# Four steps per loop body in place of two, in the mixer loop of a Mamba and mixture-of-experts block on one core

## The chip, the cores and the metric

The kernel runs on one core of a Trainium2 chip, as one program with one launch. The metric is the time of the launch on the device in microseconds (us); the median of several runs counts. The core has five engines, each with an instruction stream of its own: TensorE (PE, its weight loads PEld), VectorE (DVE), ScalarE (ACT), GpSimd (POOL) and SyncE (SP, which issues DMAs). They wait for each other through semaphores.

## The reference

```python
mod = (_silu(c) @ wmod)                      # six modulation vectors per sequence
h = _layernorm(x) * (1 + ca) + sa
x = x + ga * mixer(h)                        # 4 Mamba-2 layers, then an RMS norm
h = _layernorm(x) * (1 + cb) + sb
x = x + gb * ffn(h)                          # shared expert + top-2 of 8 experts

# one Mamba-2 layer of the mixer (D_MODEL 128, D_INNER 256, 8 heads, D_STATE 128)
zxbcdt = rmsnorm(h) @ Wi                     # z, xBC, dt
conv = cb + sum(xp[:, k:k+L, :] * cw[:, k] for k in range(4))
xBC = silu(conv); dt = softplus(dt + dtb)
hs_t = hs_{t-1} * exp(dt_t * A) + dt_t * x_t (outer) B_t
y_t = hs_t . C_t + D * x_t
h = h + (rmsnorm(y * silu(z)) * gw) @ Wo
```

x is 8 sequences of 512 tokens by 128 channels, all in float32. The recurrence over time is computed in chunks of 128 tokens with matmuls. The feed-forward part has hidden size 512.

## The kernel before

The work of the mixer is cut into STEPS = 4 layers x 8 sequences = 32 steps; step k does layer k // 8 of sequence k % 8. On every engine the function `body(k, odd, A, B, C, N)` issues its instructions of one step. Three steps overlap in it: part A works on step k (projections, the convolution taps, the decays), part B on step j = k - 1 (products within chunks, states between chunks, the output before the gate), part C on step k - 2 (norm, output projection, the addition to the residual). N prepares the norm of step k + 1.

The first three steps and the last three are written out. The steps between (k = 3 to 30) run in a loop of the engine's own (`Fori`, with a counter in a register and a compare-and-branch at the end), and before the change a body of that loop has two steps, an odd one (`odd` = 1) and an even one. The argument `odd` picks between two halves of a buffer, and k, a register, goes into the values that semaphores are waited for, into offsets of parameters and into addresses. Each such value costs the engine's sequencer a register instruction (REGISTER_ALU, or ISA where several are fused; FUSED_REGOPS in the profile). TensorE, ScalarE and VectorE have one loop of 14 iterations (`steps`). SyncE and GpSimd also load and split the expert weights on the side (W = "up" for k = 3 to 10, "down" for k = 11 to 18), and have three loops one after another, of 4, 4 and 6 iterations (`steps_with_weights`). There is no barrier at the end of an iteration: the engines are coupled through the semaphores of the body alone.

Lines of the body that are spoken of later:
- VectorE: the taps of the convolution (L1350 the first, L1354 the others), the product of decay and causal scores into M (L1370), the selection of the last column into `spend` (L1383, from `p2`, which GpSimd writes), the copy of the first chunk state (L1447, once a step, in part B), and `ti` (L1470), the body's last instruction.
- TensorE: the projections (L494, which wait for the taps that read the same bank before, and L667 for the two early ones).
- ScalarE: the decay exponentials (L951), an activation table load at the start of each step (L973), and the early tap (L942), its last instruction of a step.
- GpSimd: the two halves of a split of the expert weights (L1665, L1667; only in its first two loops), the addition to the residual (L1671), `own` (L1656), `yt` and `y2` (L1679, L1683).

After the mixer loop follow routing, the scatter of tokens to slots and the experts, all written out without a loop on the engines.

Of the kernel before, what the change touches and what calls it, by code (L numbers as in the profile page):

```python
# [21 lines left out]
NE, HE = 8, 512  # L22
STEPS = NL * NB
# [37 lines left out]
def build(nc, x, w_in, w_out, par, cst, c_t, wmod, par2, w1, w2, out):  # L61
    ctx = ExitStack()
    with ctx:
# [160 lines left out]
        ra_in = [sem(f"ra{b}_in") for b in range(NB)]  # L224
        fin_sum, fin_gb, fin_o = sem("fin_sum"), sem("fin_gb"), sem("fin_o")

        def pairs_of_steps(eng, body, first, last, **kw):

            with eng.Fori(first // 2, last // 2) as i:
                for odd in (1, 0):  # L230
                    k = eng.snap(2 * i + (2 - odd))
                    body(k, odd, A=True, B=True, C=True, N=True, **kw)

        def steps(eng, body):


            body(0, 0, A=True, B=False, C=False, N=True)
            body(1, 1, A=True, B=True, C=False, N=True)
            body(2, 0, A=True, B=True, C=True, N=True)
            pairs_of_steps(eng, body, 3, STEPS - 1)  # L240
            body(STEPS - 1, 1, A=True, B=True, C=True, N=False)
            body(STEPS, 0, A=False, B=True, C=True, N=False)
            body(STEPS + 1, 1, A=False, B=False, C=True, N=False)

        def steps_with_weights(eng, body):


            body(0, 0, A=True, B=False, C=False, N=True)
            body(1, 1, A=True, B=True, C=False, N=True, W="shared")
            body(2, 0, A=True, B=True, C=True, N=True, W="shared")  # L250
            pairs_of_steps(eng, body, 3, 3 + NE, W="up")
            pairs_of_steps(eng, body, 3 + NE, 3 + 2 * NE, W="down")
            pairs_of_steps(eng, body, 3 + 2 * NE, STEPS - 1)
            body(STEPS - 1, 1, A=True, B=True, C=True, N=False)
            body(STEPS, 0, A=False, B=True, C=True, N=False)
            body(STEPS + 1, 1, A=False, B=False, C=True, N=False)
# [20 lines left out]
        def _(sp):  # L277
# [26 lines left out]
            def body(k, odd, A, B, C, N, W=None):  # L304
# [36 lines left out]
                if W == "up" or W == "down":  # L341
# [4 lines left out]
                    for half in range(2):  # L346
                        slot = sp.snap((k - 3) * 2048 + half * 1024)
                        sp.dma_start(XS[bass.ds(slot, 1024), :].rearrange("(p n) d -> p (n d)", p=P),
                                     PADT[:, :]).then_inc(pad_out, 16)

            steps_with_weights(sp, body)


# [52 lines left out]
        def _(pe):  # L406
# [372 lines left out]
            def expert(i):  # L779
# [3 lines left out]
                for t in range(HT):  # L783
# [14 lines left out]
                    if t == 2 and i + 1 < NT:  # L798
                        turn_slots(i + 1)

            steps(pe, body)
            turn_tokens(0)
            for n in range(NB):
# [13 lines left out]
        def _(act):  # L817
# [351 lines left out]

            early_tap(0)  # L1170
            steps(act, body)
            act.wait_ge(hup, NB + STEPS)
            put_tokens(0)
# [13 lines left out]
        def _(dve):  # L1187
# [382 lines left out]
            def expert(i):  # L1570

                q = NB + i
                for t in range(HT):
# [4 lines left out]
                    if t == 2 and i + 1 < NT:  # L1578
                        low_slots(i + 1)

            steps(dve, body)
            dve.wait_ge(hup, NB + STEPS)
            stt(out=utb[:, :], in0=CST[:, K_MASK:K_MASK + P], scalar=0.0, in1=ident, op0=ALU.is_ge, op1=ALU.subtract).then_inc(setup_v, 1)
# [22 lines left out]
        def _(pool):  # L1606
# [10 lines left out]
            def body(k, odd, A, B, C, N, W=None):  # L1617
# [57 lines left out]
                if B:  # L1675

                    for t in range(2):
# [5 lines left out]
                        tt(y2[t][:, :], yt[t][:, :], zs[:, bass.ds((j % 2) * 2 * L + t * L, L)], ALU.mult).then_inc(fin_p, 1)  # L1683

            steps_with_weights(pool, body)

            exact = dict(allow_small_or_imprecise_dtypes=True)
# [119 lines left out]
```

## Time and profile before

| | us |
|---|---|
| median of 3 runs | 1163.69 (1159.37 to 1164.06) |
| profiled execution | 1162.99 |
| its span, first to last instruction | 1161.0 |
| mixer loop on VectorE, first branch-back to last branch | 146.3 to 751.8 |

The profile is of one execution. Its times count from the span's start. A row of the timeline gives an instruction's start, its duration, engine, line, operation and what it writes and reads; in brackets stands the idle time of the engine before it and what ended that, where "issue" means that the engine waited for nothing that the profile shows. Names ending in q (DVEq, ACTq) are the engine's sequencer, which handles branches and registers. The DMA part lists queues by number; two of them carry instructions.

### The profile page before, as it was taken

What the parts mean: (1) busy time and instruction counts of PE and PEld (TensorE: products, weight loads), DVE (VectorE), ACT (ScalarE), POOL (GpSimd) and SP (SyncE); (2) the same over time, 40 slices, a digit from 0 to 9 for tenths busy, and PEclk for the clock granted to TensorE, in tenths of its full rate; (3) what the DMA queues carried; (4) which work ended last, traced back from release to release, by engine and by line L of the source; (5) the groups of instructions that cost most, each with busy time, mean ns of one, the idle gap of its engine ahead of it and who ended that gap; (6) DMA issues with size and microseconds to landing.
All of it is one profiled execution on the core that took longest, in us unless ns stands there. A gap on an engine that the chain in (4) does not pass through costs nothing.

```text
span 1161.0 us, 25184 instructions
## 1 busy us (share of the span) xinstructions
PE 993.7 (86%) x6136; PEld 559.7 (48%) x6136; DVE 977.1 (84%) x1801; ACT 884.2 (76%) x1724; POOL 676.3 (58%) x853
## 2 busy tenths in 40 slices
PE   5799999999899999999999999985788767999980
PEld 4244544445444444454445444542444445777760
DVE  6779999999999999999999998974778775888865
ACT  5688999999899999999999999984556534655640
POOL 0267577766776677656655765672244551666661
PEclk9789999999999999999999999998888888999995
DMA  5111242224222432210001000100000115676638
GB/s 141 34 34 33 89 156 86 88 87 153 91 86 87 142 102 86 78 32 22 22 23 31 22 22 23 27 7 1 19 28 28 37 33 180 223 232 226 223 116 217
DMA packets 85584, 97.84 MB, mean 84 GB/s; under 512 B 20698, under 2 KB 65888, under 8 KB 85536
## 3 DMA queue, kind: packets, MB, share of 16 engines
q1 hardware_dynamic: 80544, 88.83, 24.2%
q0 software_dynamic: 4992, 8.48, 2.2%
q8 instruction: 18, 0.29, 0.1%
q14 instruction: 30, 0.25, 0.1%
HBM read 59.67 MB, written 37.83 MB: 84 GB/s over the span
## 4 chain that ended last, share of the span: by engine, by line
PE 35%; DVE 26%; issue 18%; ACT 6%; POOL 3%; DVEq 2%; DMA 1%; ACTq 0%; SPq 0%; POOLq 0%
DVE cv L1354 9%; PE bank L494 4%; PE bank L562 4%; PE bank L681 2%; PE bank L667 2%; DVE M L1370 2%; PE bank L683 2%; PE bank L682 2%; DVE cv L1350 2%; PE bank L619 2%; PE bank L693 2%; PE bank L695 2%; PE bank L692 2%; PE bank L658 2%; PE bank L640 2%
## 5 line engine op out<-in xcount | busy, mean ns | idle before, releaser
L1354 DVE SCALAR_TENSOR_TENSOR cv<-bank,PAR,cv 128x511 f32<-128x511 f32 (+2 forms) x384 | 274.1, 742 | 15.7 <-ACT cv L963 2.8
L1370 DVE SCALAR_TENSOR_TENSOR M<-E,bank 128x512 f32<-128x512 f32 x256 | 168.3, 678 | 20.7 <-ACT E L951 11.4
L1679 POOL TENSOR_TENSOR yt<-yt,ti 128x384 f32<-128x384 f32 x64 | 64.0, 1000 | 203.6 <-DVE ti L1470 203.6
L494 PE MATMUL bank<-hn,WA 128*128 128x512 f32 x256 | 144.9, 649 | 41.0 <-DVE cv L1354 40.6
L951 ACT ACTIVATE E<-bank 128x512 f32<-128x512 f32 x256 | 149.0, 595 | 31.9 <-DVE M L1370 30.1
L1710 POOL DMA_INDIRECT RS<-y,XR x92 | 98.8, 1074 | 78.7 <-DVE y L1567 55.4
L1703 POOL DMA_INDIRECT XS<-stage,IDX x64 | 65.9, 1029 | 79.2 <-DVE run L1329 62.1
L1101 ACT ACTIVATE hr<-bank,W1B 128x512 f32<-128x512 f32 x92 | 63.4, 689 | 56.7 <-PE bank L683 49.8
L562 PE MATMUL bank<-M,dtx 128*32 128x128 f32 x2048 | 82.9, 279 | 15.6 <-DVE o_sb L1389 15.1
L494 PEld LDWEIGHTS bank<-hn,WA 128*128 128x128 f32 x256 | 40.6, 194 | 111.9 <-issue 74.0
L1497 DVE TENSOR_TENSOR hL<-hr,hH 128x512 fp32r<-128x512 f32 x124 | 87.1, 702 | 4.3
L1683 POOL TENSOR_TENSOR y<-yt,zs 128x512 f32<-128x512 f32 x64 | 81.6, 1274 | 9.8 <-POOL yt L1679 7.0
L1656 POOL TENSOR_TENSOR own<-p,selb 128x512 bf16<-128x512 bf16 x64 | 72.7, 1157 | 15.5 <-PE bank L548 15.5
L1630 POOL TENSOR_TENSOR dtx<-xtok,DTW 128x256 f32<-128x256 f32 x128 | 80.6, 630 | 1.0 <-ACT xtok L971 1.0
L562 PEld LDWEIGHTS bank<-M,dtx 128*32 128x32 f32 x2048 | 49.2, 109 | 59.5 <-issue 53.2
L1495 DVE CAST hH<-hr 128x512 fp32r<-128x512 f32 x124 | 54.3, 438 | 25.6 <-ACT hr L1101 12.1
L1082 ACT ACTIVATE xbc<-cv 128x512 f32<-128x512 f32 x128 | 72.9, 619 | 0.0
L667 PE MATMUL bank<-hn,WA 128*128 128x512 f32 x128 | 65.2, 632 | 1.4 <-ACT zs L1086 0.8
L542 PE MATMUL bank<-nselb,PC 32*128 32x512 bf16 x256 | 61.3, 388 | 0.3 <-ACT E L951 0.2
L1635 POOL TENSOR_TENSOR xw<-xtok,DTW 128x256 f32<-128x256 f32 x96 | 60.9, 634 | 0.0
L971 ACT ACTIVATE xtok<-bank 128x384 f32<-128x384 f32 x128 | 56.2, 508 | 2.5 <-PE bank L527 2.4
L658 PEld LDWEIGHTS bank<-xbc,S 128*128 128x128 f32 x384 | 47.6, 191 | 17.8 <-DVE S L1457 13.6
(245 smaller groups left out, 2633.8 us busy)
## 6 DMA issues: line engine op xcount, KB each, us to landing
XS<-PADT SPq DMA_DIRECT2D x32, 520.0 KB, 4.3
WA<-w_in SPq DMA_DIRECT2D x192, 64.0 KB, 1.8
W1B<-WD SPq DMA_DIRECT2D x23, 514.0 KB
W2B<-WD SPq DMA_DIRECT2D x23, 512.5 KB
WD<-WS SPq DMA_DIRECT2D x16, 512.0 KB, 2.7
XR<-XS SPq DMA_DIRECT2D x23, 260.0 KB
RW<-w_in SPq DMA_DIRECT2D x18, 256.0 KB, 4.4
WO_raw<-w_out SPq DMA_DIRECT2D x32, 128.0 KB, 3.6
```

The source lines that it names most:

```text
L494: mm(bank[t % 2][:, :], WA[t][:, :], hn[:, :], start=True, stop=True).then_inc(pj_mm, 1)
L562: ins = mm(bank[6 + hh // 4][q:q + 32, c * CH:(c + 1) * CH], dtx[c][:, hh * HD:(hh + 1) * HD], M[2 * (hh // 4) + c % 2][:, (hh % 4) * CH:( ...
L667: mm(bank[t][:, :], WA[t][:, :], hn[:, :], start=True, stop=True).then_inc(pj_mm, 1)
L951: f(E[i % 2][:, :], bank[2 + i % 2][:, :], ACT.Exp).then_inc(e_a, 1)
L1082: f(conv_rows(t, odd), cv[t][:, :], ACT.Silu).then_inc(silu_a, 1)
L1354: stt(out=cv[t][:, s:L], in0=src[:, 0:L - s], scalar=PAR[:, bass.ds(cw + 3 - s, 1)], in1=cv[t][:, s:L], op0=ALU.mult, op1=ALU.add).then_in ...
L1370: stt(out=M[i % 4][:, :].rearrange("p (n t) -> p n t", n=4), in0=E[i % 2][:, :].rearrange("p (n t) -> p n t", n=4), scalar=1.0, in1=bank[5 ...
L1497: tt(hL[t][:, :], hr[t][:, :], hH[t][:, :].bitcast(F32), ALU.subtract).then_inc(hl_v, 1)
L1630: tt(dtx[c][:, :].rearrange("p (h d) -> p h d", h=NH), xv, DTW[:, 32 * c:32 * c + NH].unsqueeze(2).to_broadcast([P, NH, HD]), ALU.mult).th ...
L1656: tt(own[:, g * 512:(g + 1) * 512].rearrange("p (h t) -> p h t", h=4), p2[:, :].unsqueeze(1).to_broadcast([P, 4, CH]), selb[:, g * 512:(g ...
L1683: tt(y2[t][:, :], yt[t][:, :], zs[:, bass.ds((j % 2) * 2 * L + t * L, L)], ALU.mult).then_inc(fin_p, 1)
L1710: nc.gpsimd.indirect_dma_start(RS[:, :], bass.IndirectOffsetOnAxis(ap=XR[i % XD][:, (c + 1) * ROW - 1:(c + 1) * ROW].bitcast(I32), axis=0) ...
```

## The change

The helper that writes a loop body now issues four steps per iteration, with k = 4i + 3, 4i + 4, 4i + 5 and 4i + 6, in place of two. The counts divide evenly: 7 iterations on TensorE, ScalarE and VectorE, and 2, 2 and 3 on SyncE and GpSimd. No instruction of a step is changed, and neither are the steps written out before and after.

```diff
-        def pairs_of_steps(eng, body, first, last, **kw):
-
-            with eng.Fori(first // 2, last // 2) as i:
-                for odd in (1, 0):
-                    k = eng.snap(2 * i + (2 - odd))
-                    body(k, odd, A=True, B=True, C=True, N=True, **kw)
+        def fours_of_steps(eng, body, first, last, **kw):
+
+            with eng.Fori(first // 4, last // 4) as i:
+                for n in range(4):
+                    k = eng.snap(4 * i + (3 + n))
+                    body(k, (3 + n) % 2, A=True, B=True, C=True, N=True, **kw)
...
-            pairs_of_steps(eng, body, 3, STEPS - 1)
+            fours_of_steps(eng, body, 3, STEPS - 1)
...
-            pairs_of_steps(eng, body, 3, 3 + NE, W="up")
-            pairs_of_steps(eng, body, 3 + NE, 3 + 2 * NE, W="down")
-            pairs_of_steps(eng, body, 3 + 2 * NE, STEPS - 1)
+            fours_of_steps(eng, body, 3, 3 + NE, W="up")
+            fours_of_steps(eng, body, 3 + NE, 3 + 2 * NE, W="down")
+            fours_of_steps(eng, body, 3 + 2 * NE, STEPS - 1)
```

In the built program the loop bodies have, in instructions, before and now: VectorE 184 and 364, ScalarE 218 and 426, TensorE 283 and 559 (a float32 matmul counted once), GpSimd 98 and 190 (its third loop 88 and 170), SyncE 79 and 153 (62 and 122).

VectorE after the second step of a body, before the change (`ti` is the step's last result; the taps that follow the branch are those of step 31, outside the loop):

```order
L1470 TENSOR_TENSOR ti<-bank,E_0 128x384
L1470 TENSOR_TENSOR ti<-bank,E_1 128x384
L229 REGISTER_ALU
L229 COMPARE_AND_BRANCH
L1350 TENSOR_SCALAR cv<-bank,PAR 128x512
```

The same place now:

```order
L1470 TENSOR_TENSOR ti<-bank,E_0 128x384
L1470 TENSOR_TENSOR ti<-bank,E_1 128x384
L58 REGISTER_ALU x2
L1350 ISA
L1350 TENSOR_SCALAR cv<-bank,PAR 128x512
L58 ISA
```

The third step's taps stand where the branch stood; the branch comes two steps later.

ScalarE at the same place, before (the early tap L942 is the step's last instruction):

```order
L942 ISA
L942 ACTIVATE cv<-bank,PAR 128x512
L229 REGISTER_ALU
L229 COMPARE_AND_BRANCH
L973 ACT_TABLE_LOAD
```

And now:

```order
L942 ISA
L942 ACTIVATE cv<-bank,PAR 128x512
L973 ACT_TABLE_LOAD
L979 ISA
L979 ACTIVATE ax<-bank,PAR 128x128
```

Here too the table load of the third step follows at once, and the branch stands behind the fourth.

## Rows read from the trace of the kernel before

**Rows 1.** The page: busy time, share of the span, instructions
```profile
PE 993.7 (86%) x6136; PEld 559.7 (48%) x6136; DVE 977.1 (84%) x1801; ACT 884.2 (76%) x1724; POOL 676.3 (58%) x853
PE 35%; DVE 26%; issue 18%; ACT 6%; POOL 3%; DVEq 2%; DMA 1%; ACTq 0%; SPq 0%; POOLq 0%
```
**Rows 2.** Line L229, the loop's branch: count, duration ns min/median/max, first and last start
```profile
L229 ACTq COMPARE_BRANCH  x14: 40/45/45, 145.4 to 750.9; - x14
...
L229 DVEq COMPARE_BRANCH  x14: 55/68/74, 146.3 to 751.8; - x14
```
**Rows 3.** Timeline, VectorE, first tap of steps 22 and 23: start, duration
```profile
544.04 0.80 DVE L1350 TENSOR_SCALAR cv<-bank,PAR 128x512 f32<-128x512 f32 x1
...
567.42 0.81 DVE L1350 TENSOR_SCALAR cv<-bank,PAR 128x512 f32<-128x512 f32 x1 [0.40 <-issue]
```
**Rows 4.** Line L1350: what ended VectorE's idle time before it (us, times)
```profile
  issue: 5.3, 13
```
**Rows 5.** Timeline, TensorE and ScalarE in step 21, behind a branch back
```profile
525.09 1.12 PE L494 MATMUL bank<-hn,WA 128*128 128x512 f32 x2 [1.12 <-DVE cv L1354]
...
527.29 0.60 ACT L951 ACTIVATE E<-bank 128x512 f32<-128x512 f32 x1 [1.22 <-DVE M L1370]
```
**Rows 6.** Timeline, VectorE, L1447 in steps 13, 14, 15 and 21, 22, 23
```profile
353.18 0.42 DVE L1447 COPY S<-bank 128x256 f32<-128x256 f32 x1
...
376.04 0.43 DVE L1447 COPY S<-bank 128x256 f32<-128x256 f32 x1
...
400.00 0.43 DVE L1447 COPY S<-bank 128x256 f32<-128x256 f32 x1
...
539.31 0.42 DVE L1447 COPY S<-bank 128x256 f32<-128x256 f32 x1
...
562.21 0.42 DVE L1447 COPY S<-bank 128x256 f32<-128x256 f32 x1
...
585.63 0.42 DVE L1447 COPY S<-bank 128x256 f32<-128x256 f32 x1
```
**Rows 7.** Timeline, VectorE's L1383 and GpSimd beside it, steps 13, 14 and 21
```profile
347.46 1.28 POOL L1671 TENSOR_TENSOR h<-h,o_sb 128x512 f32 x1
347.80 0.98 DVE L1383 TENSOR_SCALAR spend<-CST,p 128x32 bf16<-128x32 f32 x1
...
370.34 1.27 POOL L1667 TENSOR_TENSOR WS<-RW,WS 128x512 fp32r<-128x512 f32 x1
...
371.15 0.49 DVE L1383 TENSOR_SCALAR spend<-CST,p 128x32 bf16<-128x32 f32 x1
...
534.46 0.23 DVE L1383 TENSOR_SCALAR spend<-CST,p 128x32 bf16<-128x32 f32 x1
```
**Rows 8.** Instruction queues: whole span, then 0 to 150 us, then 755 to 1161
```profile
q8 instruction: 18, 0.29, 0.1%
q14 instruction: 30, 0.25, 0.1%
...
q8 instruction: 6, 0.10, 0.3%
q14 instruction: 8, 0.07, 0.2%
...
q8 instruction: 12, 0.20, 0.2%
q14 instruction: 18, 0.15, 0.1%
```
**Rows 9.** DMA issues: KB each, median us from issue to landing
```profile
WA<-w_in SPq DMA_DIRECT2D x192, 64.0 KB, 1.8
...
WD<-PAR SPq DMA_DIRECT2D x1, 4.0 KB, 3.8
```
**Rows 10.** Busy time of PE, PEld, DVE, ACT, POOL in one step's stretch
```profile
535.20:558.10 22.90, 21.60 (x161) 11.10 (x153) 21.19 (x37) 21.37 (x46) 14.64 (x21) 1.00 0.09 25
```

## The prediction

> **What bounds the kernel now.** I read the page first, then the rows of the loop's branch, then the same instruction in step after step. The page says that no engine is alone the bound: TensorE and VectorE are each busy for about 85% of the span and the chain passes between them [rows 1]. So I looked for what the chain does where the changed code acts, at the end of a loop body. Every engine runs the mixer loop 14 times, each time with one compare-and-branch [rows 2]; 13 of them jump back (k = 5, 7, ... 29 begin behind a jump), the last falls through.
>
> Is a jump paid for? On VectorE the first instruction of a step, the tap of L1350, starts without idle time inside a body (544.04) and 0.40 us late behind a jump (567.42) [rows 3]; the group over all steps has 13 such idle times, 5.3 us together, 0.41 each, put down to "issue" [rows 4]: VectorE waits for its own sequencer, which must pass the branch and compute the registers of L1350 anew. And the idle time is on the path: TensorE stands in front of the second projection (L494) until those taps are done, 1.12 us in the step behind a jump [rows 5]; ScalarE waits 1.22 us in that step before its third decay exponential for the VectorE product that follows the taps [rows 5]. So nothing downstream absorbs a late tap.
>
> The size of it is read from a late instruction that runs once a step, the copy of L1447. In the last stretch (k = 21, 22, 23) it starts at 539.31, 562.21 and 585.63: 22.90 us for the step without a jump, 23.42 with one, 0.52 us apart. In the stretch in which expert weights are split (k = 13, 14, 15) it starts at 353.18, 376.04 and 400.00: 22.86 and 23.96, 1.10 apart [rows 6]. The second half us has a cause of its own. VectorE's L1383 takes 0.23 us when GpSimd is idle beside it (534.46), 0.49 when it meets the end of GpSimd's L1667 (371.15 to 371.64; L1667 ends at 371.61) and 0.98 when it comes just after L1671 has begun (347.80 to 348.78; L1671 runs from 347.46 to 348.74) [rows 7]. Behind a jump VectorE is half a us later against GpSimd, so it misses the gap between the two GpSimd instructions and waits for a whole one. Without a jump it doesn't.
>
> **The change part by part.** The steps, their order and their waits are the same; a body has four steps, so there are 7 iterations and 6 jumps back (into k = 7, 11, 15, 19, 23, 27), and 7 jumps go: into k = 5, 9, 13, 17 (in the stretch with weights) and 21, 25, 29.
> - Removed jumps: 4 x 1.10 + 3 x 0.52 = 4.4 + 1.6 = 6.0 us. What is late next without them? The 22.9 us step itself, which the trace shows for every second step; two steps without a jump in a row are not shown. In the first stretch VectorE reaches L1383 0.46 us before L1667 ends [rows 7], and a step that follows another without a jump has the same distance give or take 0.15, so it stays on the good side. I take the whole 6.0; its bounds are 3.6 (only 7 x 0.52, if the GpSimd wait comes back) and 6.5.
> - Branches of SyncE and GpSimd: the second has 6 us of idle time a step in front of L1679 and the first runs ahead; nothing.
> - The six jumps that stay: each now goes back over a body twice as long, and this decides the sign. The program's counts of instructions in a body are 184 to 364 on VectorE, 218 to 426 on ScalarE, 98 to 190 on GpSimd. How code reaches the engines shows in the two instruction queues. The page has 18 packets in q8 and 30 in q14; 6 and 8 of them fall before 150 us, 12 and 18 after 755 us [rows 8]. So in q8 nothing, and in q14 four packets only, move in the 600 us of the loop: the code of a body is fetched once and 13 repetitions are free. After the loop VectorE, ScalarE, GpSimd and SyncE have 864, 654, 369 and 423 instructions, 2310 in 18 packets: 128 instructions of 64 bytes, 8 KB, a packet. TensorE's are of 16 KB (0.20 MB in 12).
> - In pieces of 128, ScalarE's 218 instructions touch two or three pieces; since packets come ahead of need (the code after the loop runs without a stall at each packet), one more is on board: three or four pieces are certainly held. Its 426 instructions touch at least four, five with the one ahead. VectorE's 364 touch three only if the body begins in the first 20 instructions of a piece, else four, five with the one ahead. If four is what these engines hold, the piece with the loop's head is overwritten when its last piece begins, and each of the six jumps waits for a fetch, on both engines.
> - Price of such a fetch: the trace has none. Lower end: the weight loads WA of 64 KB, 1.8 us from issue to landing in the median. Upper end: a single small transfer, 3.8 us (4 KB) [rows 9]. [...] VectorE's fetch lies wholly on the path (its idle time behind a jump already is); ScalarE jumps 0.9 us earlier and has its 1.22 us [rows 5], so its fetch hides beside VectorE's. 6 x 2.5 = 15.0 us, between 10.8 and 22.8.
>
> [...] Rows 8 show a TensorE body that stays on board; a step of it has some 155 weight loads and as many matmuls [rows 10], so a body of two has over 600 instructions, at 256 a packet three to four pieces of 16 KB, with nothing fetched again. [...]
>
> **The sum.** The profiled execution took 1162.99 us, for a span of 1161.0 with 2 us around it; the median of the three runs is 1163.69, 0.7 above. 1163.0 - 6.0 + 15.0 = 1172.0 us.
>
> **The rivals.**
> - All bodies stay on board (the engines hold five pieces or more). Then only the removed jumps count: 1163.0 - 6.0 = 1157.0, faster, from 1156.5 to 1159.4. For it: 600 us of loop without one refetch, and TensorE demonstrably holds a body of three to four larger pieces. Against it: the need rises from three pieces to five, and no row shows that VectorE or ScalarE hold more than three. It decides as soon as capacity is five.
> - Only ScalarE's head is lost (VectorE's body happens to lie in three pieces). ScalarE's 2.5 us less its 1.22 of slack is 1.3 a jump, 7.7 in six: 1163.0 - 6.0 + 7.7 = 1164.7, no change that can be told.
> - The fetch costs no more than 1.8 us or is partly under VectorE's last instructions: 1163.0 - 6.0 + 10.8 = 1167.8. That is the low end of my forecast, which reaches from 1167.8 to 1179.8.
>
> **How the numbers follow.** The forecast has 0.50, the resident code 0.36, ScalarE alone 0.14. About 0.5%, 5.8 us, is what can be told from no change. Of the forecast's 0.50, 0.06 lies below 1169.5 (fetch under 2.1 us) and is "same", 0.44 slower. The resident case sits on the bound of 1157.9: 0.20 faster, 0.16 same. The third case gives 0.13 same and 0.01 slower. Together faster 0.20, same 0.35, slower 0.45. The range goes from 1156.5, to hold the resident case, to 1178; the forecast's own is 1167.8 to 1179.8.
>
> **What would show it.** The branch's group must have 7 executions an engine, and L1350 6 idle times behind a jump. Right: these are about 2.9 us each instead of 0.41, and the instruction queue q14 has packets all through 150 to 755 us, about nine or ten an iteration for the two engines. Wrong: no packets there, and idle times still of 0.41; then the resident case holds and steps without a jump are 22.9 us. If the steps of the first stretch without a jump are nearer to 23.4, the GpSimd wait at L1383 came back. If packets come and the idle times stay small, fetches are ahead of the jumps and my price is wrong, not the count. TensorE's L494 in the step behind a jump should wait about 1.1 us in the resident case and about 3.6 in mine.

## The result and the profile after

The changed kernel takes 1182.53 us in the median of six runs, the kernel before 1161.53 us over its six: a ratio of 1.0177, 95% interval 1.0147 to 1.0207. (One run of the changed kernel, 1241.41 us at a mean granted clock of 0.81, was disturbed and is left out of the ratio.) It is slower, as forecast, but by 21 us instead of 9, and outside the range.

The instruction queues, whole span and then 150 to 755 us, in answer to [rows 8]:

```profile
q14 instruction: 98, 0.80, 0.2%
q8 instruction: 21, 0.34, 0.1%
...
q14 instruction: 67, 0.55, 0.3%
q8 instruction: 3, 0.05, 0.0%
```

Before, q14 moved four packets of code between 150 and 755 us; now it moves 67, and 62 of them come after 190 us, some ten for each of the six jumps. TensorE's q8 has three there, all before 190 us, while its first pass is still under way: its body of four steps stays on board.

The branches and the idle time at L1350, in answer to [rows 2, 4]: count, duration and times, then idle us and number of times.

```profile
L229 ACTq COMPARE_BRANCH  x7: 40/45/45, 186.1 to 770.9; - x7
L229 DVEq COMPARE_BRANCH  x7: 60/73/74, 187.0 to 771.8; - x7
...
  issue: 25.1, 6
```

Seven branches are left, six of them jump back, and VectorE now stands idle for 4.18 us behind each, where it was 0.41. The timeline of one jump with weights (into step 11) and, in the last row, of one without (into step 27); in brackets the idle time before the row:

```profile
287.41 1.28 ACT L973 ACT_TABLE_LOAD   x1 [2.98 <-issue]
...
289.38 1.97 PE L527 MATMUL bank<-CST,xbc 128*128 128x128 f32 x8 [2.68 <-ACT u L980]
...
290.03 0.81 DVE L1350 TENSOR_SCALAR cv<-bank,PAR 128x512 f32<-128x512 f32 x1 [5.07 <-issue]
...
679.47 0.81 DVE L1350 TENSOR_SCALAR cv<-bank,PAR 128x512 f32<-128x512 f32 x1 [2.90 <-issue]
```

Both engines wait for code, 5.07 us on VectorE with weights and 2.90 without. TensorE stands still in front of its transposes (L527, 2.68 us) for ScalarE, and once more in front of L494 (1.48 us, at 294.00) for VectorE's taps. What this does to TensorE's clock stands in the rows below (the trace has the granted clock at two levels, 1.00 and 0.50): stretches behind four jumps of the changed kernel, and one away from a jump. Columns: stretch, length, TensorE's busy time and count, clock, DMA share, GB/s.

```profile
288.50:298.70 10.20, 7.84 (x21) 0.50 0.05 15
387.50:397.70 10.20, 8.13 (x21) 0.50 0.03 9
588.80:592.20 3.40, 3.40 (x8) 0.51 0.07 19
684.40:687.80 3.40, 3.40 (x8) 0.50 0.07 19
230.00:240.00 10.00, 10.00 (x90) 1.00 0.39 146
```

Behind every jump, the two that aren't shown included, the clock falls to the lower level, for 3.4 to 10.2 us. In the kernel before it never fell inside the loop. And the step as a whole, by the copy of L1447, in answer to [rows 6] (steps 14 to 17; the jump leads into step 15):

```profile
379.00 0.42 DVE L1447 COPY S<-bank 128x256 f32<-128x256 f32 x1
408.82 0.42 DVE L1447 COPY S<-bank 128x256 f32<-128x256 f32 x1
431.94 0.42 DVE L1447 COPY S<-bank 128x256 f32<-128x256 f32 x1
454.73 0.42 DVE L1447 COPY S<-bank 128x256 f32<-128x256 f32 x1
```

The step with a jump takes 29.82 us instead of 23.96; the three after it 23.12, 22.79 and 23.10. Without weights a step with a jump takes 26.77, instead of 23.42.

All kernels of this study are compared by one more number, the time of the loop in the profiled execution, from the start of L1350 in step 3 to its start in step 31 (28 steps): 652.2 us before, 677.2 after, 25.0 more. The rest of the program wasn't changed, but the profiled execution of the kernel before reached the loop 5 us later (99.9 us against 95.0). Its TensorE had run at a mean clock of 0.60 in an early stretch, where that of the changed kernel ran at 1.00 (the columns are those of the last table; the first row is the kernel before):

```profile
53.00:69.90 16.90, 15.10 (x67) 0.60 0.05 13
53.00:69.90 16.90, 14.37 (x113) 1.00 0.06 16
```

With these 5 us the two spans differ by 20.6 us and the loops by 25.0.

### The profile page after: what moved, and what is told of

The parts are those of the page before. It is cut to its first block, busy times and chain, and to the rows that moved or that the text cites. A ratio compares the mean times of both kernels' runs of the same rounds, so it can differ in the third digit from the quotient of the medians.

```text
span 1181.6 us, 24961 instructions
## 1 busy us (share of the span) xinstructions
PE 1008.1 (85%) x6136; PEld 566.2 (48%) x6136; DVE 968.7 (82%) x1801; ACT 885.1 (75%) x1724; POOL 677.6 (57%) x853
## 4 chain that ended last, share of the span: by engine, by line
PE 39%; DVE 22%; issue 18%; ACT 8%; POOL 3%; DVEq 2%; DMA 2%; ACTq 0%; SPq 0%; POOLq 0%
DVE cv L1354 7%; PE bank L494 5%; PE bank L562 4%; PE bank L681 3%; PE bank L667 2%; PE bank L683 2%; PE bank L682 2%; DVE M L1370 2%; DVE cv L1350 2%; PE bank L619 2%; PE bank L693 2%; PE bank L695 2%; PE bank L692 2%; PE bank L658 2%; DVE o_sb L1389 1%
## 5 line engine op out<-in xcount | busy, mean ns | idle before, releaser
L494 PE MATMUL bank<-hn,WA 128*128 128x512 f32 x256 | 145.4, 651 | 33.8 <-DVE cv L1354 33.3
L951 ACT ACTIVATE E<-bank 128x512 f32<-128x512 f32 x256 | 149.1, 596 | 32.3 <-DVE M L1370 30.3
L494 PEld LDWEIGHTS bank<-hn,WA 128*128 128x128 f32 x256 | 41.6, 195 | 103.3 <-issue 65.9
L527 PE MATMUL bank<-CST,xbc 128*128 128x128 f32 x384 | 57.7, 291 | 16.5 <-ACT u L980 16.5
L527 PEld LDWEIGHTS bank<-CST,xbc 128*128 128x128 f32 x384 | 48.4, 150 | 37.0 <-issue 18.6
```

Of the source, the lines that this page charges most:

```text
L494: mm(bank[t % 2][:, :], WA[t][:, :], hn[:, :], start=True, stop=True).then_inc(pj_mm, 1)
L527: ins = nc.tensor.transpose(bank[TURN_BANK[c]][:, n * P:(n + 1) * P], conv_rows(t, odd + 1, c * CH, CH), ident)
L951: f(E[i % 2][:, :], bank[2 + i % 2][:, :], ACT.Exp).then_inc(e_a, 1)
```

## The experiments

Theory: VectorE and ScalarE hold four pieces of 128 instructions of code. A loop body that touches four of them has its first piece overwritten by the one that is fetched ahead, and its jump back waits for a fetch. In e1 to e3 the size of a body was set for each engine by itself. How many pieces are held, and where in a piece a body begins, is my estimate from the packets (q14 moves 4 between 150 and 755 us before the change and 67 after it) and the counts of instructions; no row gives it directly, and e4 and e8 test it for VectorE. In every kernel below the helper has this form (the diffs of this section are laid out for reading), and `steps(eng, body, size)` passes the size on:

```diff
-            with eng.Fori(first // 2, last // 2) as i:
-                for odd in (1, 0):
-                    k = eng.snap(2 * i + (2 - odd))
+            with eng.Fori(first // size, last // size) as i:
+                for n in range(size):
+                    k = eng.snap(size * i + ((3 if size == 4 else 1) + n))
```

In e5 to e9 the first step of a body gets `odd` = 3 in place of 1, so that e6 can tell it; the half of a buffer is picked by `odd % 2`, so nothing else follows from it.

Lines from L234 on stand 4 lines lower in e1 to e3; in VectorE's section they stand 6 lower in e4 and e5, and where they were in e6 to e9. The kernels ran on several chips, so each ratio is against the kernel before on the same chip: its median was 1161.53 us beside the changed kernel, 1158.56 beside e1 to e4, 1160.95 beside e5 to e8 and 1159.71 beside e9. Across these groups ratios and loops are compared.

| kernel | body: VectorE, ScalarE, others | median us | ratio, 95% | loop us |
|---|---|---|---|---|
| before | 2, 2, 2 | 1161.53 | 1 | 652.2 |
| changed | 4, 4, 4 | 1182.53 | 1.0177 (1.0147 to 1.0207) | 677.2 |
| e1 | 4, 2, 2 | 1185.84 | 1.0244 (1.0227 to 1.0261) | 680.2 |
| e2 | 2, 4, 2 | 1179.32 | 1.0187 (1.0168 to 1.0205) | 673.1 |
| e3 | 2, 2, 4 | 1159.53 | 1.0015 (0.9999 to 1.0032) | 651.8 |
| e4 | 4 placed, 2, 2 | 1152.32 | 0.9944 (0.9921 to 0.9966) | 644.3 |
| e5 | 4, 4, 4, padding earlier | 1174.60 | 1.0134 (1.0107 to 1.0160) | 670.5 |
| e6 | 4, 2, TensorE 4 and kept busy | 1175.24 | 1.0138 (1.0115 to 1.0162) | 671.2 |
| e7 | all 28 steps written out | 1141.33 | 0.9831 (0.9815 to 0.9847) | 632.3 |
| e8 | 4 misplaced, 2, 2 | 1194.54 | 1.0290 (1.0273 to 1.0307) | 688.3 |
| e9 | VectorE, ScalarE written out | 1140.07 | 0.9840 (0.9823 to 0.9858) | 632.4 |

### e1: VectorE alone

```diff
-            steps(dve, body)
+            steps(dve, body, 4)
```

> Only VectorE has four steps per body; the other engines keep two. Theory (an engine holds four pieces of 128 instructions; VectorE's body of 364 touches four and the next is fetched ahead, so each of its 6 jumps waits for a fetch): nearly the whole loss comes back, about +18 us against before (1161.5 to about 1180), with about 4.2 us of idle time before L1350 at each of 6 jumps, and packets in q14 all through the loop, only VectorE's (some 5 per iteration). Rival A (ScalarE's fetch is what costs, VectorE's is hidden beside it): the seven removed jumps show alone, about 1155.5. Rival B (the longer bodies of TensorE, GpSimd or SyncE cost): also 1155.5.

Measured: 1185.84 us, 27 above the kernel before on that chip. The idle time before the first tap and the code packets from 150 to 755 us:

```profile
DVE cv L1354 <- issue: 26.1, 6, 5.3
...
q14 instruction: 34, 0.28, 0.1%
```

Six idle times of 4.35 us, and 34 packets, 30 more than before: five pieces an iteration over six iterations, the whole body and the piece behind it, again and again. Rivals A and B fall, and the loss is more than the 18 us that the theory gave. It is as large as with both engines late (loops of 680.2 and 677.2 us), so in the changed kernel the two fetches overlap (into step 11 ScalarE stands idle for 2.98 us while VectorE does for 5.07).

### e2: ScalarE alone

```diff
-            steps(act, body)
+            steps(act, body, 4)
```

> Only ScalarE has four steps per body (426 instructions, at least four pieces). Theory: its 6 fetches of 2.6 to 5.1 us lie beside 0.9 us of head start and 1.2 us of slack, so 1 to 3 us each come through, +6 to +16 us in all, 1168 to 1177; VectorE keeps its 13 idle times of 0.41 us. Rival A (ScalarE's fetch carries the loss): about 1182. Rival C (ScalarE's is hidden wholly): 1161.5, no change.

Measured: 1179.32 us, 21 above; beyond the theory's 6 to 16. The jump into step 15:

```profile
386.35 0.81 DVE L1354 TENSOR_SCALAR cv<-bank,PAR 128x512 f32<-128x512 f32 x1 [0.40 <-issue]
...
389.79 1.28 ACT L977 ACT_TABLE_LOAD   x1 [4.41 <-issue]
...
391.76 2.18 PE L531 MATMUL bank<-CST,xbc 128*128 128x128 f32 x9 [4.06 <-ACT u L984]
...
q14 instruction: 35, 0.29, 0.2%
```

(The last row is of 150 to 755 us.) VectorE is on time (0.40), ScalarE stands idle for 4.41 us, and TensorE waits 4.06 us in front of its first transposes for ScalarE's `u`: nearly all of the fetch comes through here. It does so only where weights are moved, at four jumps, with steps 3.9 to 5.1 us longer than before. At the two jumps without weights ScalarE stands idle for 1.88 and 1.66 us only, and the step is 1.7 and 0.7 us longer (25.15 and 24.13 us). Rival C falls. Rival A is right in what it says of the price (ScalarE's alone gives 21 us), wrong in that VectorE's is hidden (e1, 27 us).

### e3: the others

```diff
-            steps(pe, body)
-            steps_with_weights(sp, body)
-            steps_with_weights(pool, body)
+            steps(pe, body, 4)
+            steps_with_weights(sp, body, 4)
+            steps_with_weights(pool, body, 4)
```

> TensorE, GpSimd and SyncE have four steps per body, VectorE and ScalarE keep two. Theory: TensorE holds its longer body, GpSimd's and SyncE's touch three pieces at most, and none of their branches is on the path: within 2 us of before, 1161.5; at most single packets in q14 between 150 and 750 us beyond the four of before. Rival B (these engines' longer bodies carry the loss): 1170 to 1182.

Measured: 1159.53 us, no change, and a loop of 651.8; rival B falls. TensorE's 559 instructions (with float32 matmuls counted once) cost nothing, and its q8 has three packets from 150 to 755 us, as in the changed kernel.

### e4: VectorE's body placed on a piece's border

The same loop as in e1; only where it begins is changed.

```diff
-            nc.vector.memset(mean128[:, :], 1.0 / DM).then_inc(const_v, 1)
+            for n in range(85):
+                nc.vector.memset(mean128[:, n:n + 1], 1.0 / DM)
+            nc.vector.memset(mean128[:, 85:], 1.0 / DM).then_inc(const_v, 1)
```

> As e1 (four steps per body on VectorE alone), with 85 instructions more ahead of its loop (one-column memsets of the constant tile mean128 in place of one over those columns), so that by the packets' times its body of 364 begins about 10 instructions into a piece of 128 and touches three pieces in place of four. Theory (four pieces are held: three and the next one): no fetch in the loop, idle times before L1350 of 0.41 us at 6 jumps, and the gain of the seven removed jumps, 6.0 us: about 1155.5 to 1157. Rival D (the length of the body decides, wherever it lies, or fewer than four pieces are held): as e1, about 1180.

Measured: 1152.32 us, 6 under the kernel before and 33 under e1 on the same chip, and somewhat better than the theory's range. Idle before the first tap, code packets from 150 to 755 us, and the steps 14 to 17 (L1453 is L1447 of the kernel before):

```profile
DVE cv L1356 <- issue: 2.3, 6, 0.4
...
q14 instruction: 7, 0.06, 0.0%
...
370.54 0.42 DVE L1453 COPY S<-bank 128x256 f32<-128x256 f32 x1
394.52 0.42 DVE L1453 COPY S<-bank 128x256 f32<-128x256 f32 x1
417.31 0.42 DVE L1453 COPY S<-bank 128x256 f32<-128x256 f32 x1
440.10 0.43 DVE L1453 COPY S<-bank 128x256 f32<-128x256 f32 x1
```

Six idle times of 0.38 to 0.42 us, no refetching (seven packets in 600 us, where e1 has 34), 23.98 us with a jump and 22.79 without. Rival D falls: the same 364 instructions stay on board when they begin elsewhere, as the count of pieces says. The loop is 8.0 us shorter than before, for seven jumps removed.

### e5: the padding written earlier

SyncE issues XS<-PADT, two transfers a step, in the middle of the step instead of at its end. The changed kernel otherwise.

```diff
                     for t in range(5):
-                        next_projection(t)
+                        next_projection(t), pads(t, k, W)   # the two writes, at t == 2
...
                     sp.wait_ge(padt_p, 2)
-                    for half in range(2):
-                        slot = sp.snap((k - 3) * 2048 + half * 1024)
-                        ...
```

> The changed kernel (four steps on every engine), with SyncE's two writes of padding (520 KB each, XS<-PADT) issued after the step's third weight load instead of at the step's end, just ahead of the branch. Theory (a fetch waits behind the transfers that are in flight; with weights it took 4.3 to 5.2 us, without 2.9): at the four jumps of the stretch with weights L1350's idle time falls from 4.4 to 5.2 us towards 2.9 to 3.9, the two others stay at 2.9, and the time falls by 3 to 8 us below the changed kernel, 1174 to 1179. Rival E (the fetch's price has nothing to do with the writes; the stretch differs by GpSimd's work): 4.4 to 5.2 us as before and 1182.

Measured: 1174.60 us, ratio 1.0134 where the changed kernel has 1.0177, and a loop of 670.5, 6.7 shorter. VectorE's idle times in e5, then the changed kernel in the stretch of one fetch with weights and of one without (busy time and count of PE, PEld, DVE, ACT and POOL, then clock, DMA share, GB/s):

```profile
DVE cv L1356 <- issue: 19.5, 6, 3.9
...
284.00:289.00 5.00, 2.70 (x24) 1.56 (x22) 0.95 (x3) 2.01 (x4) 4.13 (x4) 0.95 0.90 305
...
676.00:679.00 3.00, 2.31 (x20) 1.30 (x20) 0.57 (x2) 0.86 (x2) 2.60 (x3) 1.00 0.11 34
```

In the changed kernel a fetch with weights runs while the DMA engines are 90% busy, without weights at 11%. With the writes out of its way the DMA engines are 36% busy in the same stretch, the four idle times with weights are 3.86, 3.52, 3.50 and 2.93 us in place of 4.43 to 5.24, the two others are as before (2.86 and 2.88), and the six together fall from 25.1 to 19.5. Rival E falls. The weight split's own write (512 KB) and the loads at the step's start are still beside it.

### e6: TensorE kept at work through the fetch

As e1, with TensorE at four steps as well. The matmuls' result is never read.

```diff
                 if A:
+                    if odd >= 2:                 # first step of a body
+                        wait(pe, t_ev, 4 * j + 1)
+                        for m in range(13):
+                            mm(bank[4][:, 384:512], mean128[:, :], mean256[:, :], start=True, stop=True)
                     project(2)
```

> As e1 (four steps on VectorE; TensorE too has four, which e3 showed to cost nothing), with 13 matmuls 128x128 of constants into a free part of bank 4 in front of the projection L494, in the first step of each body alone, so that TensorE works on through VectorE's fetch. Their result is never read. Theory (in e1 the granted TensorE clock was at half for 3.4 to 10.2 us behind every jump, and this is why a jump's step is 1.7 to 2.4 us longer than its idle time explains): the stretches at half clock vanish, steps with a jump fall from 30.1 to about 28, or 26.7 to 26, and the time is 5 to 12 us below e1's 1185.8. Rival F (the clock's drop costs nothing, the rest is the pipeline that has to fill again): the time stays within 2 us of e1, or is above it by the matmuls.

Measured: 1175.24 us, ratio 1.0138 where e1 has 1.0244. The jump into step 15 and the clock behind it in e1, then the same jump in e6, and the clock of e6 behind the jumps into steps 11 and 15 (a float32 matmul counts twice, so the 13 are x26):

```profile
395.03 1.22 PE L498 MATMUL bank<-hn,WA 128*128 128x512 f32 x1 [5.88 <-DVE cv L1358]
...
393.80:400.60 6.80, 5.57 (x9) 0.50 0.03 10
...
385.58 3.17 PE L580 MATMUL bank<-mean 128*128 128x128 f32 x26
391.38 1.12 PE L494 MATMUL bank<-hn,WA 128*128 128x512 f32 x2 [2.63 <-DVE cv L1354]
...
288.50:298.70 10.20, 7.50 (x32) 0.83 0.03 8
387.50:397.70 10.20, 7.23 (x30) 1.00 0.04 13
```

VectorE's code is late as ever (24.8 us in six idle times, against 26.1). TensorE still stands idle, but for 2.63 us instead of 5.88, and behind four of six jumps the clock stays at 1.00; behind the other two (into steps 11 and 19) it is at 0.50 for 3.4 us. Where the fetch took the same (5.06 us in e6, 5.17 in e1, into step 15), the step with the jump took 28.02 us instead of 30.02. The loop is 9.0 us shorter than e1's. The idle times account for 1.3 of that, 1.15 of it at the first jump; the other 7.7 us come with TensorE's work, although in the first step of the loop, where there is no fetch, the matmuls cost 0.75 us. Rival F falls.

### e7: everything written out

```diff
-            with eng.Fori(first // 2, last // 2) as i:
-                ...
+            for k in range(first, last):
+                body(k, k % 2, A=True, B=True, C=True, N=True, **kw)
```

> All 28 steps of the loop are written out on every engine: no branch, no register arithmetic for k. Theory: the 13 jumps of before and their GpSimd waits go (8.0 us for seven in e4, so 13 to 15 us), code streams ahead of need without stalls, and the instruction queues move packets all through the loop: 1158.6 - 14 = 1144 to 1147. Rival G (streaming the code of 28 steps is itself late at some pieces, or takes DMA time from the weights): 1150 to 1180, with idle times put down to issue spread over the loop.

Measured: 1141.33 us, 0.9831 (0.9815 to 0.9847) of the kernel before, better than expected. Code packets over the span, and the copy in two steps in a row (14 and 15):

```profile
q8 instruction: 51, 0.84, 0.3%
q14 instruction: 60, 0.49, 0.1%
...
363.55 0.43 DVE L1447 COPY S<-bank 128x256 f32<-128x256 f32 x1 [0.38 <-PE bank L641]
386.13 0.42 DVE L1447 COPY S<-bank 128x256 f32<-128x256 f32 x1 [0.37 <-PE bank L641]
```

Each step takes 22.58 us, with no idle time before L1350 at all. From 97 to 730 us, the stretch of the loop, 73 packets of code go past (37 in q14, 36 in q8), and no row of VectorE, ScalarE or TensorE's matmuls there waits for issue: code that is read in a straight line was there in time. Rival G falls. The steps are also 0.21 us shorter than those without a jump in e4. With k a constant the register instructions are gone; that they are the cause is argued, not shown.

### e8: the control for e4

`range(85)` of e4 becomes `range(110)`, and the last memset covers columns from 110 on.

> As e4 with 110 memsets ahead of VectorE's loop in place of 85, so that the body of 364 instructions begins about 35 instructions into a piece and touches a fourth. Theory: six fetches come back, time as e1, 1180 to 1187, some 30 more packets in q14 within the loop. Rival H (e4 was fast because of the memsets, or of something else that they shift, not because of the piece): as e4, 1152.

Measured: 1194.54 us. With 25 one-column memsets more the kernel's loop is 44.0 us longer than e4's (ratios of 1.0290 and 0.9944):

```profile
DVE cv L1350 <- issue: 28.3, 6, 5.9
...
q14 instruction: 35, 0.29, 0.2%
```

The fetches are back, so rival H falls. It is even slower than e1 and than the theory's 1180 to 1187. The idle times are 2.2 us longer together, and there is a second cause: steps 4, 5, 8, 9, 12, 13, 16 and 17, none of them behind a jump, take 24.0 us. In step 16:

```profile
437.94 1.27 POOL L1671 TENSOR_TENSOR h<-h,o_sb 128x512 f32 x1
438.09 1.16 DVE L1383 TENSOR_SCALAR spend<-CST,p 128x32 bf16<-128x32 f32 x1
439.17 1.16 POOL L1656 TENSOR_TENSOR own<-p,selb 128x512 bf16<-128x512 bf16 x1
```

VectorE's L1383 comes 0.15 us behind the start of GpSimd's L1671 and is held until that ends, as in [rows 7]. In e4 the same step meets the end of L1667 instead (0.45 us). Why e8 falls into this and e1, whose jumps fetch as well, doesn't (23.14 and 22.79 us there) was not tested.

### e9: written out on VectorE and ScalarE alone

```diff
-            steps(act, body)
-            steps(dve, body)
+            steps(act, body, 0)
+            steps(dve, body, 0)
```

(Size 0 writes the steps out, as in e7.)

> The 28 steps are written out on VectorE and ScalarE alone; TensorE, GpSimd and SyncE keep their loop of two steps a body. Theory (the jumps that cost are VectorE's, and the register instructions of VectorE and ScalarE account for the rest of what the flat kernel of all engines gained, 22.79 us a step down to 22.58): nearly all of the flat kernel's gain, 1141 to 1145 against 1161. Rival I (TensorE's or GpSimd's registers and branches make up the 6 us that the flat kernel gained beyond the jumps): steps of 22.8 us and 1146 to 1149.

Measured: 1140.07 us, 0.9840 (0.9823 to 0.9858), the same as e7 within the intervals, with a loop of 632.4. Rival I falls by the time. The steps aren't the same, though: 22.74 us with weights, where L1383 takes 0.92 us, and 22.38 without, where e7 has 22.58 in both. So TensorE's, GpSimd's and SyncE's loops cost nothing on balance, and what makes up this difference was not looked into.

## Why the prediction was wrong in size

**The bound and the jump's price before: right.** That a late tap is on the path showed in every kernel with VectorE's fetch. e4 is the change as it was meant, for VectorE alone, and its gain is the term that was predicted.

**Seven jumps removed, 6.0 us: right in kind, 8.0 measured** (e4's loop against the one before). That is beyond the bound of 6.5. The steps without a jump are 22.79 us when three stand in a row, instead of 22.87, and where a jump went the GpSimd wait at L1383 went with it (0.4 us there in place of 0.98). In the changed kernel itself part of this is missing, because the first and the third step behind one with a jump take 23.1 us.

**Six jumps that wait for a fetch: right.** That four pieces are held was my estimate, and no row of before shows it. For VectorE it carried: it said for e4 and e8 how many instructions to put ahead of the loop, and their loops differ by 44 us, with 7 packets in q14 from 150 to 755 us against 35. For ScalarE the runs show only that a body of 218 instructions stayed on board (4 packets before) and one of 426 didn't (35 in e2). One sign did not come as forecast: L494 was to wait about 3.6 us behind a jump, and it waits 1.48 into step 11, because TensorE has already stood still for ScalarE before.

**The price of a fetch, 2.5 us each, 15.0 in all: this is the step that failed.** No row of before shows 2.5 us for a fetch: it was my estimate, between the 1.8 and the 3.8 us of [rows 9]. The runs showed the idle time grow by 2.5 us a jump without weights and by 4.0 to 4.8 with them, and more behind it. Against e4's loop the changed kernel's is 677.2 - 644.3 = 32.9 us longer, 5.5 a jump. This is how it splits.
- The fetch alone, as VectorE's idle time, is 25.1 - 6 x 0.38 = 22.8 us, where the term had 15.0. Without weights it is what I took: 2.90 and 2.95 us less the 0.4 of any jump, 2.5. With weights the idle times were 4.43 to 5.24. The rows of [rows 9] are medians over the whole program; at the end of a step with weights SyncE has just issued 1.5 MB of writes (two of 520 KB and one of 512). e5 shows the dependence by moving two of them. The trace of before had the bytes and their place; I priced the fetch without asking what it would meet.
- The six steps with a jump are together 28.7 us longer than e4's, by the copies of L1447, which leaves 5.9 us beyond the idle time. The term left out what comes behind a fetch: TensorE stands still (2.68 and 1.48 us into step 11) and the granted clock is then 0.50 for 3.4 to 10.2 us. No row inside the loop before shows this, but its own prologue did: the clock of 0.60 from 53 to 70 us. e6 shows that keeping TensorE at work through a part of it gives back 7.7 us in VectorE's kernel. In the changed kernel itself the clock and the refilling of the pipeline were not told apart.
- The rest, some 4 us, is in steps without a jump, 23.1 us in place of 22.79 in two of three. It isn't the clock: e6 has the same 23.13, 22.79 and 23.10 behind its jump into step 15, where the clock stayed. The cause stays open.
- The upper bound of 3.8 us a jump was too low as well: no row of before had a small transfer under such traffic.

**ScalarE's slack of 1.22 us: wrong,** though it doesn't enter the sum, since VectorE's fetch covers it. I read the slack from the decay exponential L951, which waits for VectorE anyway. The consumer that matters is earlier: TensorE's transposes need `u` of L980, and e2 shows them waiting 4.06 us. The third case, 1164.7 or 2 us above before, was priced by this, with 7.7 us for ScalarE's fetches. By e2 they cost 21, and with the 8.0 us of the removed jumps off, that case would be some 13 us above before (an estimate from the loops of e2 and e4).

**The chances.** The resident code had 0.36; it exists, but as e4, where the loop is placed for it. That a body of 426 touches four pieces wherever it begins, and five with the next, was in the text and should have weighed more. The sum also started from 1163.0 us, while the kernel before has 1161.53 over six runs, so the forecast of 1172.0 stands 1.5 us nearer to the result by luck.

## What to carry to other kernels

Here the longer loop body saved little (8.0 us for seven jumps, e4) and cost much (32.9 us for six fetches, the changed kernel against e4). So count an engine's instructions in the body against the code pieces that the trace's instruction queues show, and look in the trace for packets of code inside the loop: the kernel before had 4 in the 600 us, e4 had 7, and the kernels with late jumps 34 to 68. If the trace shows a body fetched again and again, write the steps out: straight code was never waited for here, and it took 20 us off the kernel (e7, e9) where the longer loop added 21. (Writing out costs code: 111 packets in the whole of e7 against 48.) And price a stall on the path by what else is in flight at that place (2.9 us with the DMA engines 11% busy, 5.1 with 90%) and by what TensorE's clock does after it (0.50 for 3.4 to 10.2 us), not by a transfer's median alone.

## What the runs showed of the hardware

- VectorE's and ScalarE's code came in packets of 8 KB (e7: 60 in q14, 0.49 MB), TensorE's of 16 KB (e7: 51 in q8, 0.84 MB). VectorE kept a body of 364 instructions on board when it began, by the count of packets, near a packet's border (e4: 7 packets in q14 from 150 to 755 us) and fetched it anew in each iteration when it began 25 instructions later (e8: 35). TensorE kept a body of four steps in the changed kernel (none of the 21 packets of q8 between 190 and 755 us), over 1,250 instructions by the 314 weight loads and matmuls of a step in [rows 10].
- A jump to code that was not on board held VectorE for 2.9 us with the DMA engines 11% busy and for 5.1 with them 90% busy (changed kernel, into steps 27 and 11), and for up to 5.9 with them some 60% busy (e8, into step 11). It held ScalarE for 1.7 to 1.9 us in the quiet stretch and 4.1 to 4.5 in the other (e2).
- In e1 TensorE stood still for 5.88 us behind the jump into step 15, and its granted clock was 0.50 from 393.8 to 400.6 us. In e6, with 3.17 us of matmuls of no use and 2.63 us of idle time in that gap, it stayed at 1.00 (387.5 to 397.7 us); behind the jump into step 11, with 2.69 us of idle time left, it was still 0.50 for 3.4 us.
- A VectorE instruction of 0.23 us (L1383) took 1.16 us beside a GpSimd instruction that had begun 0.15 us before it. With 25 instructions more far ahead in the program this came in two of four steps of the stretch with weights (e8, L1383 at 1.16 to 1.28 us) where e4 has 0.4 us.
